# One preparation stage reordered: the head's turn ahead of the token transposes, row sums moved to VectorE, early loads in one transfer each

**Profile.** How to read it: one execution, slowest core, us unless ns; L and a number is a source line. 1 busy time by engine, 2 the same in 40 slices (tenths; PEclk the granted TensorE clock), 3 DMA queues, 4 the chain that set the end, 5 groups by cost and what they waited for, 6 DMA issues and landing times. The chain is left out here.

```text
span 1169.7 us, 24668 instructions
## 1 busy us (share of the span) xinstructions
PE 1103.9 (94%) x8096; PEld 904.3 (77%) x8096; DVE 676.0 (58%) x1029; ACT 435.4 (37%) x866; POOL 263.1 (22%) x400
## 2 busy tenths in 40 slices
PE   5999986999999999999999999999999975799998
PEld 5888865778888788888888788887888854577776
DVE  2555545576766667557676576666766647333332
ACT  4878863223333233333333233332333313122221
POOL 2122112222222223222232223222222202121220
PEclk9999997999999999999999999999999995899999
DMA  7777622312223233232232322323223225144453
GB/s 209 227 212 231 211 63 57 84 50 82 81 65 99 54 85 85 66 100 65 68 92 65 99 75 53 96 65 94 81 51 99 56 66 142 50 142 136 136 150 107
DMA packets 91288, 118.40 MB, mean 101 GB/s; under 512 B 26859, under 2 KB 44914, under 8 KB 91126
## 3 DMA queue, kind: packets, MB, share of 16 engines
q1 hardware_dynamic: 81718, 101.33, 31.1%
q10 hardware_dynamic: 9536, 16.65, 5.0%
HBM read 60.25 MB, written 24.12 MB: 72 GB/s over the span
## 5 line engine op out<-in xcount | busy, mean ns | idle before, releaser
L919 POOL TENSOR_TENSOR rot<-rot_a,rot_b 128x512 f32<-128x512 f32 x128 | 193.1, 1518 | 600.1 <-DVE rot_b L949 600.1
L812 PE MATMUL o_ps<-n_hi,c_hi 128*128 128x512 f32 x512 | 209.5, 409 | 2.5 <-DVE c_lo L989 2.5
L814 PE MATMUL o_ps<-n_hi,c_lo 128*128 128x512 f32 x512 | 203.1, 397 | 0.0
L813 PE MATMUL o_ps<-n_lo,c_hi 128*128 128x512 f32 x512 | 202.9, 396 | 0.0
L989 DVE TENSOR_TENSOR c_lo<-bank,c_hi 128x1024 fp32r<-128x1024 f32 x64 | 78.4, 1225 | 155.3 <-ACT c_hi L884 155.3
L760 PE MATMUL bank<-q_split,w_hi 128*128 128x256 f32 x512 | 145.7, 285 | 2.9 <-PEq L70 2.9
L763 PE MATMUL bank<-q_split,w 128*128 128x256 f32 x512 | 145.4, 284 | 0.0
L762 PE MATMUL bank<-q_split,w_hi 128*128 128x256 f32 x512 | 145.4, 284 | 0.0
L764 PE MATMUL bank<-q_split,w 128*128 128x256 f32 x512 | 145.4, 284 | 0.0
L761 PE MATMUL bank<-q_split,w_lo 128*128 128x256 f32 x512 | 145.3, 284 | 0.0
L812 PEld LDWEIGHTS o_ps<-n_hi,c_hi 128*128 128x128 f32 x512 | 96.8, 189 | 46.4 <-issue 27.6
(11 more groups left out here) (154 smaller groups left out, 1864.2 us busy)
## 6 DMA issues: line engine op xcount, KB each, us to landing
heads<-rot SPq DMA_DIRECT2D x512, 64.0 KB, 2.0
x_in<-in_x SPq DMA_DIRECT2D x16, 512.0 KB, 5.9
wo<-in_L_attn_w_o SPq DMA_DIRECT2D x8, 1024.0 KB, 5.7
x_res<-in_x SPq DMA_DIRECT2D x16, 512.0 KB, 4.3
s_x<-x_out SPq DMA_DIRECT2D x16, 512.0 KB, 3.1
out<-y ACTq DMA_DIRECT2D x32, 256.0 KB, 3.3
x<-s_x ACTq DMA_DIRECT2D x28, 256.0 KB, 3.2
b_rows<-s_lora_bf SPq DMA_DIRECT2D x100, 32.0 KB, 2.2
```

The source lines that it names most:

```text
L812: pe.matmul(o_ps[:, tl, :], c_hi[:, j, toks], w["n_hi"][:, n, :], start=(n == 0), stop=False)
L813: pe.matmul(o_ps[:, tl, :], c_hi[:, j, toks], w["n_lo"][:, n, :], start=False, stop=False)
L814: mm = pe.matmul(o_ps[:, tl, :], c_lo[:, j, toks], w["n_hi"][:, n, :], start=False, stop=(n == 15))
L919: nc.gpsimd.tensor_tensor(rot[:, :, g, :], rot_a[g % 2][:, :, :], rot_b[g % 2][:, :, :], ALU.add).then_inc(rope_added, 1)
```

**Starting point.**

| | before |
|---|---|
| median of 3 runs, us (lowest to highest) | 1173.31 (1170.93 to 1174.09) |
| profiled execution, us; its span, us | 1171.91; 1169.7 |
| TensorE busy in the span | 94% |
| VectorE, ScalarE, GpSimd busy | 58%, 37%, 22% |
| mean granted clock of TensorE | 0.977 |

**Reference program.**

```python
def _L0_cond_ref(x, condition, weights):
    W = weights[condition]                       # 16 matrices of 32 x 32
    return jnp.einsum('bct,bcd->bdt', x, W)

def rmsnorm(x, w):
    norm = jnp.sqrt(jnp.sum(x * x, axis=-1, keepdims=True)) * x.shape[-1] ** (-0.5)
    return x / (norm + EPS) * w

q_c = rmsnorm(hidden_states @ w_qa, g_qa)        # 512 -> 192
kv = hidden_states @ w_kva                       # 512 -> 64 + 64
k_c, k_rope = (kv[..., :KVR], kv[..., KVR:])
k_c = rmsnorm(k_c, g_kva)
# then: queries and keys per head, rotation, softmax, values, w_o; then the feed-forward part
```

**Change tried.** The early weights are laid out on the host so that each goes in by one transfer; the projection weights are issued by ScalarE's queue; identity and rotation table are issued after the first group of heads. In each step but the first, TensorE turns head 0 ahead of the token transposes. ScalarE squares the 256 columns of a tile in one instruction without accumulating, and VectorE adds them up for both tiles in two reductions behind the key products. The low part of the projection weights is made in four instructions.

```diff
-            for b in range(BT):
-                sp.dma_start(cond_w[b * S:(b + 1) * S, :, :], t["L0_cond_weights"].rearrange("s c d -> c s d"))\
-                    .then_inc(const_in, 16)
+            sp.dma_start(cond_w[:, :, :], t["cond_rows"]).then_inc(const_in, 16)
             load_x(0, 0)
-            sp.dma_start(wa_raw[:, :, 0:QR], t["L0_attn_w_qa"].rearrange("(k p) n -> p k n", p=P)).then_inc(wa_in, 16)
-            sp.dma_start(wa_raw[:, :, QR:QA], t["L0_attn_w_kva"].rearrange("(k p) n -> p k n", p=P)).then_inc(wa_in, 16)
-            sp.dma_start(ident[:, :], t["identity"]).then_inc(tab_in, 16)
-            sp.dma_start(rope_tab[:, :, :], t["rope_tokens"]).then_inc(tab_in, 16)
...
             group(0, 0)
+            sp.dma_start(ident[:, :], t["identity"]).then_inc(tab_in, 16)
+            sp.dma_start(rope_tab[:, :, :], t["rope_tokens"]).then_inc(tab_in, 16)
             output_rows(0, 0)
...
-            pool.wait_ge(const_in, 80)
+            pool.wait_ge(const_in, 32)
...
+                    turn_head(n, j, 0)
                     turn_tokens(i - 1)
-                    turn_head(n, j, 0)
                     project(i, 0)
...
-            act.wait_ge(wa_in, 32)
+            act.dma_start(wa_raw[:, :, :], t["wa_rows"]).then_inc(wa_in, 16)
+            act.wait_ge(wa_in, 16)
...
-                for k, (c, m) in enumerate([(0, QR), (QR, KVR)]):
-                    nc.scalar.activation(wa_raw[:, tl, c:c + m], a_ps[tl][:, c:c + m], ACT.Square,
-                                         accum_out=sumsq[:, tl, k:k + 1]).then_inc(squares_done, 1)
+                nc.scalar.activation(wa_raw[:, tl, 0:QR + KVR], a_ps[tl][:, 0:QR + KVR], ACT.Square).then_inc(squares_done, 1)
...
             def roots(i):
-                act.wait_ge(squares_done, 4 * i + 4)
+                act.wait_ge(sums_done, i + 1)
...
             def key_parts(i, tl):
-                dve.wait_ge(squares_done, 4 * i + 2 * tl + 2)
+                dve.wait_ge(squares_done, 2 * i + tl + 1)
...
+            def sums(i):
+                wait_for(dve, root_done, i)
+                nc.vector.tensor_reduce(sumsq[:, :, 0], wa_raw[:, 0:2, 0:QR], AX.X, ALU.add)
+                nc.vector.tensor_reduce(sumsq[:, :, 1], wa_raw[:, 0:2, QR:QR + KVR], AX.X, ALU.add).then_inc(sums_done, 1)
...
                 key_parts(i, 1)
+                sums(i)
                 invert_and_rotate(i)
```

More of the change, by code:

```diff
@@ L137, in prepare @@
         squares_done = sem("squares_done")
+        sums_done = sem("sums_done")
         root_done = sem("root_done")
@@ L480, in _ @@
         def _(dve):
+            dve.wait_ge(wa_hi_done, 1)
+            for k in range(KB):
+                ins = nc.vector.tensor_tensor(wa_lo[:, k, :], wa_raw[:, k, :], wa_hi[:, k, :].bitcast(F32), ALU.subtract)
+            ins.then_inc(wa_lo_done, 1)
             dve.wait_ge(gains_in, 80)
             nc.vector.tensor_scalar(gscale[:, :], gains[:, 0:2], QK ** -0.5, None, ALU.mult).then_inc(gs_done, 1)
-            dve.wait_ge(wa_hi_done, 1)
-            nc.vector.tensor_tensor(wa_lo[:, :, :], wa_raw[:, :, :], wa_hi[:, :, :].bitcast(F32), ALU.subtract)\
-                .then_inc(wa_lo_done, 1)
             dve.wait_ge(gs_done, 1)
-            dve.wait_ge(tab_in, 32)
             def lo(out, whole, hi):
@@ L532, in key_parts @@
             def key_parts(i, tl):
-                dve.wait_ge(squares_done, 4 * i + 2 * tl + 2)
+                dve.wait_ge(squares_done, 2 * i + tl + 1)
                 if tl == 0:
                     wait_for(dve, kr_rotated, i)
+                    if isinstance(i, int) and i == 0:
+                        dve.wait_ge(tab_in, 32)
                 kr = a_ps[tl][:, QR + KVR:QA]
@@ L1533 @@
     arrays["group_numbers"] = np.arange(GROUPS, dtype=np.float32).reshape(GROUPS, 1)
+    by_row = arrays.pop("L0_cond_weights").transpose(1, 0, 2)
+    arrays["cond_rows"] = np.ascontiguousarray(np.tile(by_row, (BT, 1, 1)))
+    down = np.concatenate([arrays.pop("L0_attn_w_qa"), arrays.pop("L0_attn_w_kva")], 1)
+    arrays["wa_rows"] = np.ascontiguousarray(down.reshape(KB, P, QA).transpose(1, 0, 2))
     t = {name: nc.dram_tensor(f"in_{name}", a.shape, mybir.dt.from_np(a.dtype), kind="ExternalInput").ap()
```

**Estimate beforehand.** In the preparation TensorE was taken as nearly always busy, so only the start and small holes between steps could move the end. 3 + 2 = 5 us off 1173.31 us gave 1168.3 us, between 1164.0 and 1173.0.

**After the run.** The kernel needs nearly the same time, 0.37% more.

The kernel after took 1175.39 us (median of 20 runs, 1173.58 to 1177.01), beside 1170.80 us for the kernel before on the same chip: a ratio of 1.0037, 95% interval 1.0028 to 1.0045. It became slower by 4.6 us. The three runs ahead of the prediction are among the 20 of the kernel before; their median, 1173.31 us, lies 2.5 us above that of all. The profiled execution of the kernel after has a span of 1173.0 us, against 1169.7 us.

The account below looks back on a forecast made before the run.

Parts of the forecast that it names:

- The start: Start of the preparation: x issued about 2.4 us earlier and loads draining sooner gain 3 us, all on the path.
- The reductions: VectorE in each preparation step: two reductions, of 384 and 128 columns, estimated at 0.65 us together.
- the chain to the root: Squares to root in each preparation step: 0.78 us before, growing by about 0.7 us through key products and reductions.
- The removed wait of ScalarE: Preparation steps: ScalarE loses most of its 15.3 us wait for the head's turn, about 0.85 us and more per step.
- elsewhere TensorE's own work covers it: Preparation steps where ScalarE does not set the pace: TensorE's own work covers the chain's growth of about 0.7 us.
- 2 us gained on the steps: All preparation steps together: 2 us gained from the small holes between steps.
- The rival of the prediction: Preparation: reductions cost twice the estimate, scaled z 0.65 us later in 16 steps, 10 us lost, 1180 us; slower 0.10.

**Why the prediction was wrong.**

The main cause of the slower time is a wait in TensorE's fixed order. The head's turn, put ahead of the token transposes, must wait until VectorE has made the low part of y (what is left of the mixed tokens when their rounded high part is taken off), because that is read out of the PSUM tile into which the head's turn writes. In every second step VectorE makes it only after the reductions and after the rotary split of the query weights. Moving these four split instructions behind the low parts of y, with everything else of the change kept, brought the kernel from 1.0037 times the time of before to 0.9951 times (1166.88 us). It also cut TensorE's wait in a pair of steps from about 1.2 to 0.18 us, and the pair from 18.45 to 17.45 us. Without that wait, or the wait for the scaled z where this comes first, a pair takes 17.27 to 17.35 us in the kernel before, in the kernel after and in each variant with a part undone or moved, so to within 0.08 us the pairs differ by this wait alone. What the moved split would give the kernel before is not shown.

- **The start, put at 3 us, all of it on the path.** The second step's mixing did start 2.96 us earlier, and the new loads alone gained 2.6 us (0.9976, interval 0.9961 to 0.9990). The size was near, but "all of it on the path" failed: in the one trace of the kernel with the loads alone, TensorE then stood 2.23 us for the first step's scaled z in place of 0.83 us, since ScalarE was at work without a pause up to it, and the first token transposes started only 1.70 us earlier. Then a stretch at a mean granted clock of 0.65 took back 1.59 us, and attention starts no earlier (162.14 against 161.92 us). The five traces with the new loads have ten later blocks of attention in 481.5 to 481.6 us, the three without in 482.1 us; nothing here explains that. With the rearranged arrays present and unread the ratio was 1.0003, so their presence alone does not explain the gain. Where the rest of the 2.6 us comes from stays open, and that it came out near 3 us is partly luck. Single traces scatter by 1 to 3 us through stretches at half clock.
- **The reductions, put at 0.65 us, and the chain to the root at 0.7 us longer.** The two took 0.73 us (75.64 to 76.37 us), and from squares to root it became 1.53 us in place of 0.78 us. These two sizes were about right. The Trainium skill says in "VectorE: DVE Perf Modes", under "The perf-mode tier table", that tensor_reduce has the 1x mode only; with the 0.96 GHz of its "Specifications" I estimate 384 / 0.96 = 0.40 us for the larger one. The trace about agrees: 0.45 us from its start to the next instruction's.
- **The removed wait of ScalarE "just pays for it", and "elsewhere TensorE's own work covers it"; 2 us gained on the steps.** This step failed: in place of a gain of 2 us, the steps lost about 7 us. ScalarE's wait for the turned head did fall, from 15.3 to 7.6 us. But I asked only when the scaled z would be ready, and took the head's turn for work that can always run meanwhile. I did not ask what the head's turn itself waits for. Before, it waited for the low part of y too, unseen, since the token transposes ran in that time: the low part ended at 77.69 us and the head's turn began at 77.84 us. With the head first, that wait became open, and the ready transposes stood behind it. With the squares and sums as before but the head's turn first, TensorE waited 0.76 us per pair and the pair took 18.03 us. With the reductions but the old order it waited 0.83 us and took 18.18 us. With both it took 18.45 us, with neither 17.74 us: the order costs 0.29 us alone, the reductions 0.44 us alone, the two 0.71 us together. So the costs about add up, and the reductions, which the removed wait was to pay for, are the larger. Seven pairs give 7 x 0.71 = 5.0 us, and attention starts 167.78 - 162.14 = 5.6 us later than with the loads alone. The medians say 7.2 us; the rest is not located, and the two traces compared are single ones.
- **The queues.** The Trainium skill says in "PSUM — Partial Sum Buffer", under "Engine vs sequencer instructions", that the queues of ScalarE, VectorE and GpSimd are strictly first in, first out, and that matmuls start in program order. The traces agree: with z ready at 78.35 us the transposes started at 79.75 us, behind the head's turn.
- **The rival of the prediction, that the root delays z in all 16 steps and 1180 us result,** named the right chain, but put the reductions at twice the estimate and the delay on z alone. They took about what was estimated. With the old order they delayed z by 0.42 us, in every second step only; with the head first the delay met the head's turn, through the low part of y.

So of the measured 4.6 us, the loads gave back about 2.6 us, and the order of the head's turn and the reductions together took about 7 us: 1.0037 / 0.9976 = 1.0061, or 7.2 us.

**What to carry to other kernels.**

Before an instruction is pulled ahead in an engine with a fixed order, list every semaphore it waits for, and see by the trace when each is given, also those that cost nothing so far because the wait of the instruction ahead hid them. A filler for a wait is only one if its own inputs are ready before the wait begins. Work that is moved to another engine delays what stands behind it in that engine's order, as the two reductions did here: there the order should follow who is waited for first, and here a move of four instructions turned a loss of 0.37% into a gain of 0.49%.

**What the hardware showed that I had not expected.**

Short holes of TensorE are followed by a stretch at the lower of its two clocks (1.2 of 2.4 GHz) in some executions and not in others, with the same instructions. In the kernel after, TensorE stood still from 20.2 to 22.2 us, and this is its clock behind it (us of the window, busy time with the number of instructions for PE, PEld, DVE, ACT and POOL, granted clock, DMA share, GB/s):

```profile
20.20:22.20 2.00, 0.00 (x0) 0.00 (x0) 1.96 (x8) 1.72 (x6) 0.78 (x3) 1.00 0.75 157
22.20:26.00 3.80, 3.74 (x17) 3.69 (x18) 0.51 (x1) 1.35 (x3) 1.22 (x6) 0.55 0.05 12
```

The six token transposes took 1.49 us there, and 0.82 us in later steps. The last block of attention has a hole of 3.4 us in all kernels. In the windows of the kernel after (same columns), the clock falls behind it:

```profile
946.10:949.10 3.00, 0.00 (x0) 0.00 (x0) 2.90 (x4) 0.00 (x0) 0.00 (x0) 1.00 0.23 89
949.10:952.10 3.00, 2.90 (x37) 2.12 (x38) 0.66 (x2) 1.03 (x1) 0.00 (x0) 0.76 0.00 0
952.10:955.10 3.00, 3.00 (x10) 2.35 (x10) 0.61 (x1) 0.20 (x1) 0.00 (x0) 0.67 0.00 0
```

In those of the kernel with the loads alone it does not:

```profile
940.00:943.00 3.00, 0.00 (x0) 0.00 (x0) 2.90 (x4) 0.00 (x0) 0.00 (x0) 1.00 0.20 76
943.00:946.00 3.00, 2.93 (x40) 2.17 (x41) 0.66 (x2) 1.02 (x1) 0.00 (x0) 1.00 0.00 0
946.00:949.00 3.00, 3.00 (x15) 2.43 (x14) 1.29 (x2) 1.03 (x1) 0.00 (x0) 1.00 0.00 0
```

That block took 966.78 - 942.26 = 24.5 us in the first and 959.10 - 936.12 = 23.0 us in the second. The kernel before had 23.0 us in one trace, with a granted clock of 1.00 behind the hole, and 25.8 us in the other, with windows of 0.72, 0.50 and 0.65. So a difference of 1 to 3 us between two single traces of this kernel can come from the clock alone, and only the medians of many runs tell such changes apart.
